# Loading the sort's rows for two groups at a time into four buffers, with the first two pairs at two places of the counting

## The edit

Each of the row buffers gets four places. One set of seven DMA issues loads two neighbouring groups, into places 0 and 1 or 2 and 3. Pair 0 is issued after iteration 16 of the counting and pair 1 after iteration 32, where before the groups 0 and 1 were issued after iteration 24. In the sort, pair m (groups 2m and 2m+1) is issued when the groups up to 2m-3 have left their buffers. The waits of the readers and the indices follow.

```diff
-            hx_row = sb("hx_row", [P, 2, GE], BF16, edges)
-            low_row = sb("low_row", [P, 2, 2, GE], BF16, edges)
-            pre_in = sb("pre_in", [P, 2, G * NB], F16, edges)
+            hx_row = sb("hx_row", [P, 4, GE], BF16, edges)
+            low_row = sb("low_row", [P, 2, 4, GE], BF16, edges)
+            pre_in = sb("pre_in", [P, 4, G * NB], F16, edges)
...
-            def load_group(sp, g, par):
-                one = bass.ds(g, 1)
-                line = lambda r: rows_d[r:r + 1, :].rearrange("o (g e) -> (o g) e", e=GE)[one, :]
+            def load_pair(sp, m, par):
+                one, two = bass.ds(m, 1), slice(2 * par, 2 * par + 2)
+                line = lambda r: rows_d[r:r + 1, :].rearrange("o (m k e) -> (o m) k e", k=2, e=GE)[one, :, :]
                 for r, (at, n) in enumerate(((0, NB), (NB, R_FINE - NB), (R_FINE, R_DST - R_FINE), (R_DST, NB))):
-                    sp.dma_start(hx_row[at:at + n, par, :], line(r).to_broadcast([n, GE])).then_inc(s_ld[par], 16)
+                    sp.dma_start(hx_row[at:at + n, two, :], line(r).to_broadcast([n, 2, GE])).then_inc(s_ld[par], 16)
                 for s in range(2):
-                    sp.dma_start(low_row[:, par, s, :], line(4 + s).to_broadcast([P, GE])).then_inc(s_ld[par], 16)
-                sp.dma_start(pre_in[:, par, :], pre_d[one, :, :].rearrange("o p n -> (o p) n")).then_inc(s_ld[par], 16)
+                    sp.dma_start(low_row[:, s, two, :], line(4 + s).to_broadcast([P, 2, GE])).then_inc(s_ld[par], 16)
+                sp.dma_start(pre_in[:, two, :], pre_d.rearrange("(m k) p n -> m p k n", k=2)[one, :, :, :].rearrange("o p k n -> (o p) k n")
+                             ).then_inc(s_ld[par], 16)
...
-                    with sp.Fori(0, NB // 2) as it:
+                    with sp.Fori(0, NB // 3) as it:
                         store(it)
                     sp.wait_ge(s_rowst, 16)
-                    for g in range(2):
-                        sp.wait_ge(s_ps[g], 16)
-                        load_group(sp, g, g)
-                    with sp.Fori(NB // 2, NB) as it:
+                    sp.wait_ge(s_ps[0], 16)
+                    sp.wait_ge(s_ps[1], 16)
+                    load_pair(sp, 0, 0)
+                    with sp.Fori(NB // 3, 2 * NB // 3) as it:
+                        store(it)
+                    sp.wait_ge(s_ps[2], 16)
+                    sp.wait_ge(s_ps[3], 16)
+                    load_pair(sp, 1, 1)
+                    with sp.Fori(2 * NB // 3, NB) as it:
                         store(it)
...
-                    def load(g, par):
-                        sp.wait_ge(s_hx, g - 1)
-                        sp.wait_ge(s_far, g - 1)
-                        sp.wait_ge(s_tab, g - 1)
-                        load_group(sp, g, par)
+                    def load(m, par):
+                        sp.wait_ge(s_hx, m * 2 - 2)
+                        sp.wait_ge(s_far, m * 2 - 2)
+                        sp.wait_ge(s_tab, m * 2 - 2)
+                        load_pair(sp, m, par)
...
-                    with sp.Fori(1, NG // 2) as i:
+                    with sp.Fori(1, NG // 4) as i:
                         load(i * 2, 0)
                         load(i * 2 + 1, 1)
...
-                        act.wait_ge(s_ld[par], (g - par) * 56 + 112)
+                        act.wait_ge(s_ld[at // 2], (g - at) * 28 + 112)
...
-                        act.activation(low[:, par, :, :], low_row[:, par, :, :], ACT.Abs, bias=minus_part[:, 0:1]).then_inc(s_far, 1)
+                        act.activation(low[:, par, :, :], low_row[:, :, at, :], ACT.Abs, bias=minus_part[:, 0:1]).then_inc(s_far, 1)
...
-                        v.wait_ge(s_ld[par], (g - par) * 56 + 112)
+                        v.wait_ge(s_ld[at // 2], (g - at) * 28 + 112)
```

More of the change, by code:

```diff
@@ L168, in build @@
             zero = sb("zero", [P, TILES * HF // 8], F32, edges)
-            hx_row = sb("hx_row", [P, 2, GE], BF16, edges)
-            low_row = sb("low_row", [P, 2, 2, GE], BF16, edges)
-            pre_in = sb("pre_in", [P, 2, G * NB], F16, edges)
-            s_ld = [sem(f"group_loaded{k}") for k in range(2)]
+            hx_row = sb("hx_row", [P, 4, GE], BF16, edges)
+            low_row = sb("low_row", [P, 2, 4, GE], BF16, edges)
+            pre_in = sb("pre_in", [P, 4, G * NB], F16, edges)
+            s_ld = [sem(f"pair_loaded{k}") for k in range(2)]
             s_hf = sem("heads_cleared")
-            def load_group(sp, g, par):
-                one = bass.ds(g, 1)
-                line = lambda r: rows_d[r:r + 1, :].rearrange("o (g e) -> (o g) e", e=GE)[one, :]
+            def load_pair(sp, m, par):
+                one, two = bass.ds(m, 1), slice(2 * par, 2 * par + 2)
+                line = lambda r: rows_d[r:r + 1, :].rearrange("o (m k e) -> (o m) k e", k=2, e=GE)[one, :, :]
                 for r, (at, n) in enumerate(((0, NB), (NB, R_FINE - NB), (R_FINE, R_DST - R_FINE), (R_DST, NB))):
-                    sp.dma_start(hx_row[at:at + n, par, :], line(r).to_broadcast([n, GE])).then_inc(s_ld[par], 16)
+                    sp.dma_start(hx_row[at:at + n, two, :], line(r).to_broadcast([n, 2, GE])).then_inc(s_ld[par], 16)
                 for s in range(2):
-                    sp.dma_start(low_row[:, par, s, :], line(4 + s).to_broadcast([P, GE])).then_inc(s_ld[par], 16)
-                sp.dma_start(pre_in[:, par, :], pre_d[one, :, :].rearrange("o p n -> (o p) n")).then_inc(s_ld[par], 16)
+                    sp.dma_start(low_row[:, s, two, :], line(4 + s).to_broadcast([P, 2, GE])).then_inc(s_ld[par], 16)
+                sp.dma_start(pre_in[:, two, :], pre_d.rearrange("(m k) p n -> m p k n", k=2)[one, :, :, :].rearrange("o p k n -> (o p) k n")
+                             ).then_inc(s_ld[par], 16)
             with ExitStack() as ctx:
@@ L534, in _, with lows @@
                 def _(act):
-                    def lows(g, par):
-                        act.wait_ge(s_ld[par], (g - par) * 56 + 112)
+                    def lows(g, at):
+                        par = at % 2
+                        act.wait_ge(s_ld[at // 2], (g - at) * 28 + 112)
                         if not first(g, 2):
                             act.wait_ge(s_lk, (g - 1) * NBANK)
-                        act.activation(low[:, par, :, :], low_row[:, par, :, :], ACT.Abs, bias=minus_part[:, 0:1]).then_inc(s_far, 1)
+                        act.activation(low[:, par, :, :], low_row[:, :, at, :], ACT.Abs, bias=minus_part[:, 0:1]).then_inc(s_far, 1)
                         act.wait_ge(s_far, g + 1)
@@ L554, in group @@
                         if not last:
-                            lows(g + 1, (at + 1) % 2)
+                            lows(g + 1, (at + 1) % DEEP)
                     act.wait_ge(s_m2, 2)
@@ L603, in _, with prepare, table @@
                     v.wait_ge(s_m2, 3)
-                    def prepare(g, par):
-                        v.wait_ge(s_ld[par], (g - par) * 56 + 112)
+                    def prepare(g, at):
+                        par = at % 2
+                        v.wait_ge(s_ld[at // 2], (g - at) * 28 + 112)
                         if not first(g, 2):
                             v.wait_ge(s_lk, (g - 1) * NBANK)
-                        v.tensor_scalar(hx[0:R_END, par, :], hx_row[0:R_END, par, :], digit[0:R_END, 0:1], None, ALU.is_equal
+                        v.tensor_scalar(hx[0:R_END, par, :], hx_row[0:R_END, at, :], digit[0:R_END, 0:1], None, ALU.is_equal
                                         ).then_inc(s_hx, 1)
-                    def table(g, par):
+                    def table(g, at):
+                        par = at % 2
                         if not first(g):
                             v.wait_ge(s_tab, g)
-                        v.tensor_tensor(tab[:, par, :, :], pre_in[:, par, :].rearrange("p (j a) -> p j a", j=G),
+                        v.tensor_tensor(tab[:, par, :, :], pre_in[:, at, :].rearrange("p (j a) -> p j a", j=G),
                                         row(tab[:, 1 - par, G - 1, :], P, G, NB), ALU.add).then_inc(s_tab, 1)
@@ L629, in finish @@
                             if b == 0 and not last:
-                                table(g + 1, 1 - par)
+                                table(g + 1, (at + 1) % DEEP)
                         one = bass.ds(g, 1)
@@ L642, in _ @@
                     for k in range(DEEP):
-                        prepare(k + 1, (k + 1) % 2)
+                        prepare(k + 1, (k + 1) % DEEP)
                         finish(k, k)
@@ L646, in _ @@
                         for k in range(DEEP):
-                            prepare(i * DEEP + (k + 1), (k + 1) % 2)
+                            prepare(i * DEEP + (k + 1), (k + 1) % DEEP)
                             finish(i * DEEP + k, k)
@@ L650, in _ @@
                         if k < DEEP - 1:
-                            prepare(NG - DEEP + k + 1, (k + 1) % 2)
+                            prepare(NG - DEEP + k + 1, (k + 1) % DEEP)
```

## What the kernel has to compute

```python
edge_index = jnp.stack([src, dst])
h = jnp.maximum(_layernorm(x, axis=-1), 0.0)
x = x + _L0_gnn_ref(h, edge_index, L0_gnn_W, L0_gnn_att, L0_gnn_bias)
h = jnp.maximum(_layernorm(x, axis=-1), 0.0)
x = x + _L1_gnn_ref(h, edge_index, edge_attr_64, L1_gnn_W1, L1_gnn_b1, L1_gnn_W2, L1_gnn_b2)
...
# L0: softmax of the scores over the edges of one source, then a sum over the edges of one destination
seg_max = jax.ops.segment_max(alpha, row, num_segments=N)
...
out = jax.ops.segment_sum(msg, col, num_segments=N)
# L1: one message for each edge, then a sum over the edges of one source
msg = jnp.concatenate([x[row], x[col], edge_attr], axis=-1)
h = jax.nn.relu(msg @ W1 + b1)
out = jax.ops.segment_sum(h @ W2 + b2, row, num_segments=x.shape[0])
```

## Baseline

| quantity | value |
|---|---|
| time before, median of 3 | 5443.73 us (5441.06 to 5444.43) |
| profiled execution, its own time | 5449.52 us |
| profiled execution, span | 5447.7 us |
| mean granted TensorE clock of the span | 0.903 |
| busy share PE, DVE, ACT, POOL | 75%, 66%, 56%, 60% |
| mean DMA rate over the span | 135 GB/s |

### Its profile

One profiled execution on the slowest core, in us unless ns is written; L12 is line 12 of the kernel. 1 busy time (PEld: TensorE's weight loads), 2 busy tenths in 40 slices (PEclk: granted clock), 3 DMA queues, 4 the chain that ended last, 5 costly groups with the idle time before them and its releaser, 6 DMA issues. The chain is left out here.

```text
span 5447.7 us, 99010 instructions
## 1 busy us (share of the span) xinstructions
PE 4081.6 (75%) x22798; PEld 3399.7 (62%) x22799; DVE 3594.4 (66%) x8070; ACT 3044.9 (56%) x4591; POOL 3259.0 (60%) x3491
## 2 busy tenths in 40 slices
PE   5777777777777777700599987777777777777778
PEld 5666666666666666600599975666666666666666
DVE  8855444444444444429999986777777777777776
ACT  5455555554555554401577756666666666666665
POOL 2257777777777777750000004777777777777774
PEclk9988888888888888855799999999999999999999
DMA  8875555555555555596200036666666666666665
GB/s 303 305 214 147 139 140 139 137 140 141 139 139 140 142 138 138 154 89 18 58 0 0 0 87 173 144 147 147 144 147 144 147 146 144 147 144 147 146 144 138
DMA packets 1212394, 735.04 MB, mean 135 GB/s; under 512 B 929706, under 2 KB 1031268, under 8 KB 1205580
## 3 DMA queue, kind: packets, MB, share of 16 engines
q1 hardware_dynamic: 862700, 336.19, 31.5%
q0 software_dynamic: 131616, 276.04, 17.6%
q10 hardware_dynamic: 218048, 122.49, 7.6%
HBM read 562.85 MB, written 165.09 MB: 134 GB/s over the span
## 5 line engine op out<-in xcount | busy, mean ns | idle before, releaser
L1057 POOL DMA_INDIRECT g_q<-q_d,g_aux x1664 | 1576.8, 948 | 1406.7 <-DMA pw<-g_q 899.9
L575 POOL DMA_INDIRECT rec_d<-rec,place x1568 | 1541.2, 983 | 500.1 <-issue 476.0
L1359 PE MATMUL g_hp<-pw,g_mix 128*128 x3328 | 879.4, 387 | 308.0 <-ACT g_mix L1256 299.8
L688 PE MATMUL lk<-tab_sd,low 128*128 128x196 f32 x3136 | 1056.6, 424 | 0.0
L1370 PE MATMUL g_ap<-g_hid,g_oh 128*128 128x256 f32 x3328 | 882.4, 388 | 139.7 <-DVE agg L1162 135.6
L624 DVE TENSOR_REDUCE rank<-equal 128x4 f32<-128x512 bf16 x392 | 261.5, 684 | 1027.1 <-ACT equal L552 1022.1
L1276 ACT ACTIVATE g_hid<-g_q 128x512 f32<-128x512 f32 x832 | 524.0, 630 | 715.0 <-DVE g_q L1148 701.5
L1359 PEld LDWEIGHTS g_hp<-pw,g_mix 128*128 128x128 f32 x3328 | 618.3, 191 | 466.7 <-issue 390.4
L1148 DVE TENSOR_TENSOR g_q<-g_hp,g_q 128x512 f32<-128x512 f32 x832 | 573.2, 689 | 477.8 <-DMA g_q<-q_d,g_aux 320.5
L685 PE MATMUL lk<-mask,hx 122*128 122x245 bf16 x1568 | 480.9, 307 | 430.8 <-ACT low L541 430.8
L552 ACT ACTIVATE equal<-rk,minus_two 128x512 bf16<-128x512 f32 x392 | 260.6, 685 | 969.7 <-DMA rec_d<-rec,place 618.2
(11 more groups left out here) (231 smaller groups left out, 5054.5 us busy)
## 6 DMA issues: line engine op xcount, KB each, us to landing
low_row<-rows_d SPq DMA_DIRECT2D x392, 256.0 KB
rec_d<-pad ACTq DMA_DIRECT2D x49, 1152.0 KB, 4.2
g_ea<-rec_d SPq DMA_DIRECT2D x208, 256.0 KB, 4.3
rec<-in_ea ACTq DMA_DIRECT2D x196, 256.0 KB
hx_row<-rows_d SPq DMA_DIRECT2D x392, 98.0 KB
g_lrow<-low_row_d SPq DMA_DIRECT2D x208, 128.0 KB, 4.5
g_q<-q_d,g_aux POOLq DMA_INDIRECT x1664, 3.1
rec_d<-rec,place POOLq DMA_INDIRECT x1568
```

What stands on the lines that cost most here:

```text
L575: pool.indirect_dma_start(rec_d, bass.IndirectOffsetOnAxis(ap=place[0:n, at, j:j + 1], axis=0), rec[0:n, at, j, :], None).then_inc(s_sc[at ...
L688: mm = pe.matmul(to[:, NB:LK], low[:, par, 1, slots], tab_sd[:, :, :].rearrange("p h a -> p (h a)"), start=False, stop=True, skip_group_ch ...
L1057: pool.indirect_dma_start(qg[:, par, j, :], None, q_d, bass.IndirectOffsetOnAxis(ap=aux[:, par, j, F_IDX - F_LOW:REC - F_LOW].bitcast(I32) ...
L1359: mm = pe.matmul(hp[u][:, k * HID:(k + 1) * HID], mix[:, par, 2 * u + k, :], pw[:, bass.ds(b[k], 1), :].rearrange("p o f -> p (o f)"), sta ...
```

## A guess before measuring

The prediction took GpSimd's scatters to bound the sort (0 us) and the counting's load pauses to change the end: two of 9.5 us, 19 us less 11 us, +8 us, so 5451 us, between 5443 and 5460.

## Measured

New time over old: 1.0017, so close to no change.

| kernel | median (range), runs | ratio to before, 95% interval |
|---|---|---|
| before | 5444.02 us (5435.91 to 5449.50), 34 | |
| with the change | 5453.52 us (5447.79 to 5457.20), 34 | 1.0017 (1.0012 to 1.0022) |

The change makes the kernel 9.5 us slower (difference of the medians). The profiled execution took 5456.89 us, its span is 5455.1 us.

What follows compares the result with a forecast made beforehand.

Steps and rivals of the forecast that it cites:

- What bounds the end, and the sum: Counting alone changes the end: two load pauses, 19 us, less the old 11 us, +8 us; sort 0 us.
- The size of a pause: In the counting, the old load pause costs 11.1 us and each of the two new ones 9.5 us.
- this sign: In the counting, seven issues in place of fourteen, rows twice as long, shorten each pause: 9.5 us, not 11.1 us.
- The sort gives nothing back: In the sort, GpSimd's scatters set the pace, 1.28 us each; loads in pairs change 0 us there.
- The strongest way to the other side: Counting pauses under half of 11.1 us, sort scatters 0.02 us shorter: 31 us gained, 5413 us; faster by over 0.2%: 0.06.

## Afterwards

### Why the prediction was right

What bounds the end, and the sum. The main cause of the slowdown is the second pause of the counting: the changed kernel loads four groups there in place of two, at two places, and each time ScalarE waits 10.25 and 10.82 us for a prefix store that stands behind the loads in SyncE's queue, where it waited 11.85 us once before. A pause is counted as what its stretch takes beyond ordinary iterations of 5.13 us. By the traces the pauses cost 21.7 us against 12.2 us, +9.5 us, and the median rose by 9.5 us (ratio 1.0017, interval 1.0012 to 1.0022). That the two agree to a tenth is chance: the interval is 5 us wide. With the second pair moved out of the counting, and all else kept, the ratio was 1.0005 (0.9996 to 1.0014). With three more pairs loaded in the counting it was 1.0079 (1.0063 to 1.0096), 11.3 us for each pair more.

Over all kernels, what the traces give for the pauses, less the 12.2 us of before, stands against what the chip measured (the ratio of the runs less 1, times the time before; the plain differences of the medians are, in the same order, 2.7, 1.3, 6.0, 5.9, 9.5, 39.4 and 45.0 us):

| kernel | pauses: extra us in all | less 12.2 | measured change, us (interval) |
|---|---|---|---|
| one pair in the counting | 11.3 | -0.9 | +2.7 (-2.2 to +7.6) |
| two pairs, loads on ScalarE's queue | 14.7 | +2.5 | +1.6 (-3.3 to +6.5) |
| old form, one group at each of two places | 17.2 | +5.0 | +4.9 (0.0 to +9.8) |
| both pairs at one place | 17.9 | +5.7 | +6.5 (+1.6 to +11.4) |
| the change | 21.7 | +9.5 | +9.3 (+6.5 to +12.0) |
| old form, three pauses more | 47.7 | +35.5 | +38.1 (+28.8 to +47.3) |
| the change, three pairs more | 53.5 | +41.3 | +43.0 (+34.3 to +52.2) |

Neighbours among the first five rows are closer than their intervals, and the first two stand in the other order; but each sum lies inside its interval, and the last two rows leave little room for another cause of this size.

The size of a pause. The prediction put the old pause at 11.1 us and each new one at 9.5 us, +8 us in all. It compared the long iteration with the one just ahead, 5.68 us, which the loads had already stretched; against the median of 5.13 us the old pause cost 12.2 us. A new one cost 10.6 and 11.1 us. The old pause was too small by 1.1 us and the two new ones together by 2.7 us, in the same direction, so the difference of 8 us came out only 1.5 us low. The path was foreseen; that the sum came so near is in part luck, since the 9.5 us for a new pause were an estimate for which no row gave the size, and the two errors cancel in part.

Why a pair in fewer, longer issues is cheaper, and by how little. A pause for two groups costs 12.2 us in the old form (11.9 us as the mean of four others) and 10.8 us as the mean of the eight in the new form. The prediction expected this sign and gave shorter issue as the reason; 14 issues became seven. SyncE's queue before and with the change, the first loads of a pause and the stores behind them:

```profile
166.68 2.53 SPq L179 DMA_DIRECT2D hx_row<-rows_d  x4
175.91 2.36 SPq L248 DMA_DIRECT2D pre_d<-src_i  x4
```
```profile
124.08 2.59 SPq L179 DMA_DIRECT2D hx_row<-rows_d  x4
128.35 2.65 SPq L249 DMA_DIRECT2D pre_d<-src_i  x4
```

The stores are issued 9.2 us after the first load in the old form and 4.3 us after it in the new one, 4.9 us sooner. But they then take 9.3 us to land (median of the four) in place of 6.2 us. So issue is shorter as foreseen, and over half of the gain is lost again: as the same bytes are loaded in both, more of them are probably still on their way when the stores are issued. How much of the rest is due to the issues, and how much to the longer rows, was not tested.

What two places cost. Taken apart, the +9.5 us are three terms: -1.4 us for the cheaper form (12.2 to 10.8 us), +7.1 us for two groups more in the same pause (10.8 to 17.9 us), and +3.8 us for having two pauses (17.9 to 21.7 us). The kernel before, with one group at each of two places, shows the last term as well: 17.2 us against 12.2 us. So a pause costs 4 to 5 us by itself, and about 3.6 us for each group that it loads, the group's issues included. Where the seven issues stayed and only the bytes doubled, from one group (8.6 us) to a pair (10.8 us), the second group cost 2.2 us. The prediction took the price of a pause whole and did not ask for its parts, so it could not say that four groups at one place would be cheaper than at two. What the 4 to 5 us consist of was not tested. About 0.5 us is the restart: from ScalarE's first prefix behind a pause to its next fill the traces show 4.7 us, at a granted clock of 0.50, against 4.1 to 4.4 us in ordinary iterations at 1.00.

The sort gives nothing back. This was foreseen: GpSimd issues a scatter each 1.28 us whatever the loads do, 389 in 500 us before and 391 after, with nothing but its own issue gaps between them. The whole sort took 2041.2 us before and 2038.0 us after; four other traces with loads in pairs gave 2036.5, 2033.9, 2037.2 and 2044.0 us, and two more of the old form 2038.9 and 2040.0 us. The 3.2 us are within that spread.

The strongest way to the other side. The prediction named one way in which the kernel could get faster, by 31 us: new pauses under half of 11.1 us, and scatters shorter by 0.02 us each because fewer load packets compete with them. The pauses were 10.6 and 11.1 us, and the scatters took 981 ns in place of 983 ns over the whole sort, although the DMA engines' busy share did fall there, from 0.57 to 0.48.

What stays open. Moved to ScalarE's queue, the loads cost 7.3 us a pause, not 10.8 us, and the first store behind them landed in 6.7 us, not 10.0 us; without loads a store takes 3.3 us. So the place in the queue made at most about half of what the store was late, and the rest came with the shared DMA engines. But ScalarE lost 5.34 us to issuing in that run, so what the shared engines alone would cost the kernel has not been separated. A kernel with no load in the counting at all was not tried.

### What to carry to other kernels

Before prefetching more of the next stage, look for slack in the present one. Here the next stage went at GpSimd's pace, so the prefetch bought nothing, and the present stage, its DMA already 0.83 to 0.87 busy, paid for it in full. A load placed in a queue of stores that the compute waits for was here a pause of the whole pipeline. Keep such loads off that queue (7.3 us a pause in place of 10.8 us, even with the issuing put on ScalarE, which the stage needs), or put all of them at one place, since each pause has a price of its own (3.8 us here). A wait that shrinks is no proof that its cause has shrunk: read how long the awaited DMA itself took. Measure a pause against the median iteration, not the one beside it, and multiply it when its price is as small as the spread of the runs.

### What the runs showed of the hardware that was not expected

Loads of two neighbouring groups in one DMA kept the DMA engines less busy for the same bytes: 0.48 against 0.57 of the time at 139 GB/s in 500 us of the sort, with 17,337 packets in the queue of the loads against 28,729.

One scatter of GpSimd near the end of the sort took 6.75 us where its neighbours take 0.97 us. It lasted while VectorE added a bias over 6,272 elements a partition (kernel before, timeline):

```profile
2313.36 0.96 POOL L575 DMA_INDIRECT rec_d<-rec,place  x1 [0.30 <-issue]
...
2313.85 6.68 DVE L664 TENSOR_TENSOR xb<-xb,bias_b 128x6272 f32<-128x6272 f32 x1
2314.62 6.75 POOL L575 DMA_INDIRECT rec_d<-rec,place  x1 [0.30 <-issue]
2321.68 0.97 POOL L575 DMA_INDIRECT rec_d<-rec,place  x1 [0.30 <-issue]
```

The add ends at 2320.53 us and the scatter at 2321.37 us. The other seven traces of this study show the same long scatter (6.39 to 7.47 us). Both inputs of the add lie in the SBUF, and so does the scatter's tile of places. The Trainium skill, "SBUF — State Buffer", section "SBUF: two separate sides", says that a VectorE instruction with two SBUF inputs holds a port pair for its whole length against a GpSimd operation that reads the SBUF. The 6.75 us agree with that, though no run here took the add away, and no trace shows which access of the scatter was held up.
